# A graph network's edge sums: where in TensorE's order the placing of a chunk stands

### Which function is being tuned?

```python
W = (edge_attr @ ew + eb).reshape(E, 16, 16)      # one 16x16 matrix per edge
xj = h[src]                                       # the source node's row
msg = jnp.einsum('ei,eio->eo', xj, W)
agg = jax.ops.segment_sum(msg, dst, num_segments=N)
h = agg + h @ rw + rb                             # then batchnorm and relu, or relu
```

### What was edited?

TensorE's order in step c becomes: three picks of chunk c+1, placing of chunk c-1, sums of chunk c, two picks of chunk c+1. The placing of the last chunk of a layer follows the rounds. The placing of chunk c now waits for the add of chunk c-2, where it waited for that of chunk c-3. VectorE's order is the same, written in another way.

```diff
+        def back(r, j, n):
+            return (r, j - n) if j >= n else (r - 1, j - n + SLOTS)
+
...
                     pe.wait_ge(s_gcopy, c + 1 + done)
                     pe.wait_ge(s_place, c + 1 + done)
                     if not first:
-                        pe.wait_ge(s_add, c - SLOTS + 1 + done)
+                        pe.wait_ge(s_add, c - SLOTS + 2 + done)
...
                     then = ahead(r, j, last, 1)
                     if then:
                         pick_a_step(*then, first and j + 1 < SLOTS)
+                    if not (first and j == 0):
+                        place_step(*back(r, j, 1), first)
                     sum_step(r, j, first)
                     if then:
                         pick_b_step(*then, first and j + 1 < SLOTS)
-                    place_step(r, j, first)
...
                 rounds(pe, step)
+                place_step(ROUNDS - 1, SLOTS - 1, False)
...
                     place_step(r, j, first)
-                    if j:
-                        add_step(r, j - 1, first)
-                    elif not first:
-                        add_step(r - 1, SLOTS - 1, False)
+                    if not (first and j == 0):
+                        add_step(*back(r, j, 1), first)
```

### Where does the old version spend its time?

One profiled execution on the slowest core, in us unless ns is written; L12 is line 12 of the kernel. 1 busy time (PEld: TensorE's weight loads), 2 busy tenths in 40 slices (PEclk: granted clock), 3 DMA queues, 4 the chain that ended last, 5 costly groups with the idle time before them and its releaser, 6 DMA issues.

```text
span 7704.7 us, 196975 instructions
## 1 busy us (share of the span) xinstructions
PE 7579.8 (98%) x61932; PEld 6713.8 (87%) x61932; DVE 6762.5 (88%) x13536; ACT 5155.3 (67%) x15772; POOL 5603.9 (73%) x5593
## 2 busy tenths in 40 slices
PE   6999999999999999999999999989999999999999
PEld 5999999999998599999999999949999999999994
DVE  7999999999998499999999999949999999999992
ACT  4666667777776466777777777736777777777772
POOL 4777777777776577777777777747777777777771
PEclk9999999999999699999999999969999999999995
DMA  2111111111111011111111111101111111111110
GB/s 57 31 31 31 31 31 31 31 31 31 31 31 28 16 31 31 31 31 31 31 31 31 31 31 31 29 15 31 31 31 31 31 31 31 31 31 31 31 31 11
DMA packets 617665, 232.34 MB, mean 30 GB/s; under 512 B 430737, under 2 KB 616308, under 8 KB 617360
## 3 DMA queue, kind: packets, MB, share of 16 engines
q1 hardware_dynamic: 442224, 186.48, 9.4%
q0 software_dynamic: 175392, 45.25, 8.4%
HBM read 225.27 MB, written 5.94 MB: 30 GB/s over the span
## 4 chain that ended last, share of the span: by engine, by line
PE 64%; POOL 1%; issue 1%; DVE 0%; DMA 0%; DVEq 0%; ACT 0%; POOLq 0%
PE ps_p L461 51%; PE ps_g L490 6%; PE ps_g L502 2%; PE ps_g L501 1%; PE ps_p L545 1%; PE ps_p L546 1%; POOL zxs L378 1%; PE ps_g L560 1%; PE ps_g L558 0%; DMA zxs<-h_table,src_s 0%; DMA h_table<-h_rows 0%; DVE zxs L829 0%; DVE hots_a L787 0%; DVE h_rows L978 0%; DVE h_rows L980 0%
## 5 line engine op out<-in xcount | busy, mean ns | idle before, releaser
L378 POOL DMA_INDIRECT zxs<-h_table,src_s x5481 | 5494.7, 1003 | 1773.7 <-issue 1731.7
L461 PE MATMUL ps_p<-h_split,hots_a 125*128 125x320 f32 x23490 | 3660.2, 313 | 56.7 <-DVE hots_a L787 56.7
L461 PEld LDWEIGHTS ps_p<-h_split,hots_a 125*128 125x128 f32 x23490 | 3454.4, 188 | 222.2 <-issue 210.6
L596 ACT ACTIVATE hots_b<-code_s,rowpart_neg 125x256 fp32r<-125x256 f16 x3915 | 1650.3, 497 | 2175.8 <-PE ps_p L461 2141.0
L461 PE MATMUL ps_p<-h_split,hots_b 125*128 125x320 f32 x15660 | 2505.7, 314 | 0.1
L461 PEld LDWEIGHTS ps_p<-h_split,hots_b 125*128 125x128 f32 x15660 | 2299.0, 188 | 182.8 <-ACT hots_b L602 157.3
L610 ACT ACTIVATE onehot<-iota,fact_s 128x32 f32<-128x32 f32 x9396 | 2069.0, 307 | 0.0
L787 DVE TENSOR_SCALAR hots_a<-code_s,rowpart 125x384 fp32r<-125x384 f16 x3915 | 1405.3, 425 | 296.6 <-PE ps_p L461 292.7
L829 DVE TENSOR_TENSOR zxs<-attr_s,zxs 128x384 f32<-128x384 f32 x3132 | 1538.1, 553 | 102.0 <-DMA zxs<-h_table,src_s 6.6
L802 DVE TENSOR_TENSOR picked<-ps_p,masks 128x960 f32<-128x960 f32 (+1 forms) x1566 | 1544.2, 986 | 44.2 <-issue 13.3
L602 ACT ACTIVATE hots_b<-hots_b 125x1280 fp32r<-125x1280 f32 x783 | 984.8, 1258 | 0.0
(11 more groups left out here) (98 smaller groups left out, 1565.8 us busy)
## 6 DMA issues: line engine op xcount, KB each, us to landing
code_s<-code_table SPq DMA_DIRECT2D x783, 156.2 KB
zxs<-h_table,src_s POOLq DMA_INDIRECT x5481
attr_s<-in_edge_attr SPq DMA_DIRECT2D x783, 48.0 KB
src_s<-in_src SPq DMA_DIRECT2D x783, 6.0 KB
fact_s<-facts_table SPq DMA_DIRECT2D x783, 9.0 KB
facts_table<-g_sum SPq DMA_DIRECT2D x1, 2349.0 KB, 7.0
h_table<-h_rows SPq DMA_DIRECT2D x3, 781.2 KB
g_sum<-in_dst SPq DMA_DIRECT2D x1, 1566.0 KB, 23.8
```

What stands on the lines that cost most here:

```text
L378: pool.indirect_dma_start(out=to, out_offset=None, in_=h_table, in_offset=bass.IndirectOffsetOnAxis(ap=rows[:, t:t + 1], axis=0)).then_inc ...
L461: last = mm(ps_p[:, bank, 0:PART * D], hot[:, m, k * P:(k + 1) * P], h_split[:, h, m, :], start=(m == 0 and h == 0), stop=(m == PARTS - 1 ...
L596: last = nc.scalar.activation(hot_b[:, m, :], code_s[j][:, TRIPLE * P:], ACT.Abs, bias=rowpart_neg[0:ROWS, m:m + 1])
```

### What were the times without the change?

| | before |
|---|---|
| median of 3 runs | 7708.39 us (7708.33 to 7733.57) |
| profiled execution, its own time | 7706.47 us |
| its span | 7704.7 us |
| TensorE matmul busy | 7579.8 us, 98% |
| TensorE weight load busy | 6713.8 us, 87% |
| VectorE busy | 6762.5 us, 88% |
| ScalarE busy | 5155.3 us, 67% |
| GpSimd busy | 5603.9 us, 73% |
| mean granted TensorE clock | 0.969 |

### Did it help?

The edit hardly moved the run time (+0.32%).

| | before | after |
|---|---|---|
| median of 9 runs | 7708.39 us (7705.05 to 7733.57) | 7741.28 us (7738.58 to 7746.14) |
| ratio of all runs compared, 95% interval | | 1.0032 (1.0021 to 1.0043) |
| span of the profiled execution | 7704.7 us | 7739.5 us |
| TensorE matmul busy | 7579.8 us | 7513.5 us |
| mean granted TensorE clock | 0.969 | 0.969 |

What follows compares the result with a forecast made beforehand. The prediction took TensorE's 9.15 us per chunk as the bound, matched by a new equally long loop through VectorE. Stalls of 0.05 us over 783 chunks add 40 us to 7708 us, giving 7750 us, range 7695 to 7860 us.

Steps and rivals of the forecast that it cites:

- The main cause: On VectorE, the add waits behind the later placing, so hots_a starts 1.21 us later; slack before the three picks shrinks to 0.12 us.
- The size of the ring: Three picks, placing, add, hots_a, mask, product, back to three picks: claimed as long as TensorE's own 9.15 us.
- the handover: From VectorE's masked product back to TensorE's three picks: about 0.11 us, the time seen the other way, against 0.12 us slack.
- unevenness: Handover and uneven steps stall TensorE before the picks: 0.05 us per chunk, 40 us over 783 chunks; 0.2 us would be 157 us.
- TensorE's own sum stays 9.15 us: On TensorE, the change removes no instruction and only moves the placing, so its work per chunk stays 9.15 us.
- the missing idle time of the matmul rows: On TensorE, a gain needs idle time at the placing's old place; the rows show none. Faster by over 0.5%: chance 0.05.
- The expectation that the gathers would not matter within 15 us: Made for the follow-up with six GpSimd gathers per chunk instead of seven: 7741 us within 15 us.

### Why was the prediction right, and where its reasons were wrong?

The forecast was 7750 us with a range of 7695 to 7860 us. Its likeliest outcome, with a chance of 0.52, was slower by over 0.5%. The time was 7741.28 us against 7708.39 us before, 0.4% more by the medians and 0.3% by the ratio of all runs compared, so the outcome fell within 0.5%, which had a chance of 0.43.

**The main cause, right.** The forecast said that the add now stands behind a placing that starts only where the three picks end, that hots_a, the mask and the masked product follow it on VectorE, and that the next three picks need the masked product: a ring as long as TensorE's own chunk. It is this ring that sets the pace of the changed kernel: it takes 9.195 us per chunk, where a chunk of the kernel before took 9.152 us. With one more comparison of 0.2 us between the add and hots_a, the changed kernel took 7924.69 us, 183 us more or 0.234 us per chunk, and the kernel before, with the same comparison, 7707.48 us, no more than without it. With hots_a done ahead of the add, and nothing else altered, the changed kernel took 7696.77 us, 44.5 us less, and TensorE no longer waited for the masked product.

**The size of the ring, nearly right, in part by luck.** The forecast had the banks free 9.03 us after the last three picks began and allowed 0.11 us for the handover, 9.14 us. It then put 0.05 us of unevenness, which it worked out from no row, on a chunk of 9.15 us. Measured over 210 chunks, the ring by itself takes 9.195 us, without any unevenness to add: three picks to the add 5.352 us (forecast 5.34), the two adds with the gap to hots_a 0.616 us (forecast 0.57), hots_a to the end of the masked product 3.13 us (forecast 3.12), the handover back 0.095 us. Two errors inside the first of these cancel: the placing started 4.49 us after the three picks and not 4.59, and the add 0.87 us after the placing and not 0.75. The whole ring is 0.043 us per chunk longer than the 9.152 us of before, 34 us in 783 chunks.

**"TensorE's own sum stays 9.15 us", wrong.** It fell to 8.82 us. This shows only where nothing else holds the kernel: with hots_a ahead of the add, one of seven gathers fewer and two of the twelve distance operations fewer from which ScalarE makes the one-hot matrices of the sums, all of TensorE's work being done, the chunk took 8.818 us and the kernel 7444.54 us. The forecast read the placing as a block of 0.64 us that costs the same anywhere, and took the missing idle time of the matmul rows as proof that moving it gains nothing. But matmul ends are modelled, and the cost lay in the changes between groups of 128 columns and narrow ones: before, the weight load stood idle 0.19 us ahead of the sums and 0.21 us ahead of the three picks, and with the placing between picks and sums neither gap is there; a 0.23 us gap behind the sums and a 0.12 us gap inside the placing stay. That the width makes the gaps is read from where they stand; no run changed a width by itself. The Trainium skill, "TensorEngine Tiling (Array Packing)", section "Key Properties", says that a change of tiling mode drains TensorE, while a change of tile does not. By that rule, if the 16-column placing and the 32-column sums share a mode, two of four changes fall away when they stand side by side; the trace agrees, with two of four gaps gone and 0.33 us less per chunk, though it does not show the modes.

**So the right time came partly from two errors against each other.** The change did not add 0.04 us of waiting to a TensorE that works 9.15 us. It took 0.24 us of work off it (8.91 us in the changed kernel: 5.868 us from three picks to two picks and 3.04 us for the two) and gave it back 0.29 us of waiting for the masked product (two picks to three picks 3.327 us against 3.038 us). The further 0.09 us down to 8.82 us come only once the three picks need not wait.

**Why cutting the ring alone returns so little.** There is one buffer of hots_b, the one-hot matrices that the two picks read, so ScalarE starts the next when the two picks are done, and the next two picks wait for it. This ring takes 9.126 us: 3.255 us from the start of the two picks to ScalarE's, 5.818 us to the end of hots_b, with the twelve distances in between, and 0.053 us back. With hots_a ahead of the add and one gather fewer, TensorE waited for hots_b at nearly every chunk and the kernel took 7684.97 us; with two distances fewer as well, 0.42 us less on ScalarE, it took 7444.54 us. The kernel before was thus within 0.03 us of a second limit, which its rows hide behind TensorE's 98%.

**GpSimd's gathers are not the pace, but not free.** The chain that ended last ran 43% over them, and their busy and idle time grew by 34 us, just the loss, as it would with any loss. Yet with all seven gathers and hots_a ahead of the add the loss was gone. One gather fewer left GpSimd idle for 1.6 us in each chunk, and the changed kernel still took 7713.74 us. Nearly all of the 27.5 us that it gained are those of hots_a, 1.654 us instead of 1.687 us from its start to the mask, in the middle of the ring. The expectation that the gathers would not matter within 15 us was wrong for that reason. In the kernel with hots_a ahead of the add and all seven gathers they can become a limit: its ten runs spread from 7684 to 7715 us, and a profiled run of 7712.27 us had 124.6 us of VectorE's waiting for gathers, nearly all in layer two; with six gathers all four runs lay at 7684 to 7686 us. Why some runs wait for the gathers and others do not stays open.

### What carries over to other kernels?

When a step is moved on one engine, follow who waits for its result on the next engine, and what stands behind that wait in the program order there. An idle time of 0.3 us just ahead of an operation does not make room for anything behind it. A busy share of 98% on a pipelined TensorE still holds the changes between kinds of matmul; look at the idle time of the weight load between groups, and try groups of like tile width side by side. Before counting on such a gain, measure the other rings of the same chunk (here VectorE's at 9.20 us and ScalarE's at 9.13 us), for the next longest one is all that is given.

### What did the runs show of the hardware?

- Four changes between full width and narrow tiles left TensorE's weight load idle, for 0.19, 0.23, 0.12 and 0.21 us per chunk. Two of them (0.19, 0.21 us) vanished when the 16-column placing and the 32-column sums stood side by side; TensorE's chunk fell from 9.152 to 8.818 us with the same 61932 matmuls.
- From a masked product's end on VectorE to the first matmul that waited for it, 0.095 us passed on average (0.05 to 0.15 us in all but about one chunk in a hundred). From the start of the placing, two matmuls of 128 columns and two of 16, to the add that waited for it, 0.87 us.
- A comparison of 128x128 on VectorE is shown with 0.29 us in the changed kernel but lengthened its chain by 0.20 us, as the next operation starts before its shown end. In the kernel before its median was 456 ns; why was not looked for.
- The chain that ended last can name an engine (GpSimd, 43%) whose relief by one seventh of its gathers moved the time from 7741.28 to 7713.74 us, 0.4%.
